# Row sums of a latent attention inverted on partitions: a 128x8 tile between two PE steps, in place of a 128x256 tile

### Which function is being tuned?

```python
scores = jnp.einsum('bhqd,bhkd->bhqk', q, k) * scale
scores = jnp.where(causal[None, None], scores, -jnp.inf)
attn = jax.nn.softmax(scores, axis=-1)
out = jnp.einsum('bhqk,bhkd->bhqd', attn, v)
return out.transpose(0, 2, 1, 3).reshape(Bx, Tx, C) @ W_o
```

### What does the change do?

The row sums of a pair are picked out of the copied output by two products whose stationary side is the output itself (128 rows by 128 queries) and whose moving side is four columns of `pick`, so that they land as 128 queries by 2x4. VectorE inverts this 128x8 tile. Eight products, each with one inverted column (repeated 32 times) as the stationary side and the identity as the moving side, spread the inverses over the four heads' 32 partitions. VectorE multiplies the output with them out of PSUM. The new picking step stands in TensorE's list behind the values of the even units (from u = 2 on), the spreading where the old one stood, and the inversion in VectorE's list ahead of the maxima of the odd units.

```diff
-        rtot = sb("a_rtot", [P, T])
+        rtot = sb("a_rtot", [P, 2, HG])
...
+            def invert_sums(m):
+                dve.wait_ge(s_sq, m + 1)
+                if m >= 1:
+                    dve.wait_ge(s_ps, m)
+                v.reciprocal(rtot[:], pairs[3][:, m % 2, 0:2 * HG].rearrange("p (q j) -> p q j", j=HG)).then_inc(s_rr, 1)
+
             def norm_output(m, parts=1):
...
                 for part in range(parts):
-                    own = slice(part * n, (part + 1) * n)
-                    st.link(v.reciprocal(rtot[:, own], pairs[3][:, m % 2, T + part * n:T + (part + 1) * n]))
                     rows = oT[:, g, b * T + part * n:b * T + (part + 1) * n]
-                    v.tensor_tensor(rows, rows, rtot[:, own], ALU.mult).then_inc(s_on, 1)
+                    v.tensor_tensor(rows, rows, pairs[3][:, m % 2, T + part * n:T + (part + 1) * n], ALU.mult).then_inc(s_on, 1)
...
             for u in range(NU):
+                if u >= 2 and u % 2 == 1:
+                    invert_sums(u // 2 - 1)
                 if u + 2 < NU:
                     maxima(u + 2)
...
             copy_output(NU // 2 - 1)
+            invert_sums(NU // 2 - 1)
...
+            def sums_by_query(m):
+                b, q, g = units[2 * m]
+                pe.wait_ge(s_oc, m + 1)
+                for i in range(2):
+                    mm = pe.matmul(pairs[3][:, m % 2, i * HG:(i + 1) * HG], oT[:, g, b * T + i * P:b * T + (i + 1) * P],
+                                   pick[:, :, 0], start=True, stop=True)
+                mm.then_inc(s_sq, 1)
+
             def spread_sums(m):
-                b, q, g = units[2 * m]
-                pe.wait_ge(s_oc, m + 1)
-                pe.matmul(pairs[3][:, m % 2, T:2 * T], pick[:].rearrange("p j e -> p (j e)"), oT[:, g, b * T:(b + 1) * T],
-                          start=True, stop=True).then_inc(s_ps, 1)
+                pe.wait_ge(s_rr, m + 1)
+                for i in range(2):
+                    for j in range(HG):
+                        mm = pe.matmul(pairs[3][j * HV:(j + 1) * HV, m % 2, T + i * P:T + (i + 1) * P],
+                                       rtot[:, i, j:j + 1].to_broadcast([P, HV]), ident[:, :], start=True, stop=True)
+                mm.then_inc(s_ps, 1)
...
                 unit_values(u)
+                if u >= 2 and u % 2 == 0:
+                    sums_by_query(u // 2 - 1)
...
+            sums_by_query(NU // 2 - 1)
             spread_sums(NU // 2 - 1)
```

More of the change, by code:

```diff
@@ L794, in latent_attention @@
         s_tc = sem("a_probs_transposed_copied")
+        s_sq = sem("a_sums_by_query")
+        s_rr = sem("a_sums_inverted")
         s_ps = sem("a_sums_spread")
@@ L1163, in unit_values, with spread_sums @@
                 mm.then_inc(s_o, 1)
-            def spread_sums(m):
+            def sums_by_query(m):
                 b, q, g = units[2 * m]
                 pe.wait_ge(s_oc, m + 1)
-                pe.matmul(pairs[3][:, m % 2, T:2 * T], pick[:].rearrange("p j e -> p (j e)"), oT[:, g, b * T:(b + 1) * T],
-                          start=True, stop=True).then_inc(s_ps, 1)
+                for i in range(2):
+                    mm = pe.matmul(pairs[3][:, m % 2, i * HG:(i + 1) * HG], oT[:, g, b * T + i * P:b * T + (i + 1) * P],
+                                   pick[:, :, 0], start=True, stop=True)
+                mm.then_inc(s_sq, 1)
+            def spread_sums(m):
+                pe.wait_ge(s_rr, m + 1)
[4 more added lines that the diff above has]
+                mm.then_inc(s_ps, 1)
             def project_rows(i):
```

### What did one profiled run look like?

The page is one execution under the profiler, slowest core; times in us unless marked ns, Lnnn a source line. Parts: engine busy times, 40 slices in busy tenths (PEclk is TensorE's granted clock), DMA queues, the critical chain, the costliest instruction groups (busy, mean ns, idle before and its releaser), DMA issues. The chain is left out here.

```text
span 796.0 us, 14119 instructions
## 1 busy us (share of the span) xinstructions
PE 702.3 (88%) x5348; PEld 390.7 (49%) x5348; DVE 484.6 (61%) x816; ACT 396.8 (50%) x540; POOL 63.3 (8%) x89
## 2 busy tenths in 40 slices
PE   7997988799999999999999999999398887289993
PEld 4664555434344343443434434433256555279993
DVE  3744888679698696996978969800752566310001
ACT  3353233466666666666666666688017562122231
POOL 2450001000000000000000000000531000200001
PEclk9998999999999999999999999999799999579997
DMA  7699547651424323242323240000592000274412
GB/s 209 171 263 273 153 133 185 153 134 40 91 46 76 72 59 84 47 79 52 80 51 80 51 80 1 2 1 2 153 343 71 1 2 0 80 284 163 152 62 66
DMA packets 51800, 80.47 MB, mean 101 GB/s; under 512 B 5756, under 2 KB 34428, under 8 KB 51740
## 3 DMA queue, kind: packets, MB, share of 16 engines
q1 hardware_dynamic: 48480, 70.23, 32.1%
q0 software_dynamic: 3264, 9.44, 5.4%
HBM read 61.57 MB, written 18.09 MB: 100 GB/s over the span
## 5 line engine op out<-in xcount | busy, mean ns | idle before, releaser
L414 DVE TENSOR_REDUCE wq<-bank 128x1 f32<-128x512 f32 x448 | 277.0, 683 | 24.8 <-PE bank L544 24.5
L369 ACT ACTIVATE probs<-score_a 128x1024 f32<-128x1024 f32 x128 | 131.1, 1024 | 71.5 <-PE score_a L634 70.0
L642 PE MATMUL bank<-probs,values 128*17 128x256 f32 x2048 | 160.5, 386 | 0.1
L369 ACT ACTIVATE probs<-score_b 128x1024 f32<-128x1024 f32 x128 | 131.1, 1025 | 57.3 <-PE score_b L634 55.8
L544 PE MATMUL bank<-kst,qst 96*128 96x512 bf16 x448 | 128.7, 384 | 0.0
L634 PE MATMUL score_a<-qst,kst 98*128 98x256 bf16 x512 | 77.6, 273 | 11.5 <-DVE qst L427 8.2
L634 PE MATMUL score_b<-qst,kst 98*128 98x256 bf16 x512 | 77.8, 274 | 2.0 <-ACT probs L369 2.0
L544 PEld LDWEIGHTS bank<-kst,qst 96*128 96x128 bf16 x448 | 29.9, 96 | 90.1 <-DVE wq L414 80.3
L634 PEld LDWEIGHTS score_a<-qst,kst 98*128 98x128 bf16 x512 | 47.1, 98 | 47.3 <-issue 11.7
L576 PE MATMUL bank<-probs,wk 128*128 128x512 f32 x128 | 63.9, 617 | 5.6 <-DMA bk<-in_L_xattn_bk 5.6
L634 PEld LDWEIGHTS score_b<-qst,kst 98*128 98x128 bf16 x512 | 47.0, 97 | 40.0 <-issue 11.9
(11 more groups left out here) (194 smaller groups left out, 618.0 us busy)
## 6 DMA issues: line engine op xcount, KB each, us to landing
w<-in_L_ffn_W SPq DMA_DIRECT2D x19, 1024.0 KB, 6.1
k_parts<-parts SPq DMA_DIRECT2D x32, 384.0 KB, 6.0
kst<-k_parts SPq DMA_DIRECT2D x24, 384.0 KB, 5.0
probs<-in_ctx SPq DMA_DIRECT2D x16, 512.0 KB, 5.5
kst<-k_parts SPq DMA_DIRECT2D x24, 256.0 KB, 5.3
kst<-k_parts POOLq DMA_DIRECT2D x8, 384.0 KB, 5.9
kst<-k_parts SPq DMA_DIRECT2D x24, 128.0 KB, 5.7
kst<-k_parts POOLq DMA_DIRECT2D x8, 256.0 KB, 6.5
```

The source lines that it names most:

```text
L369: act.activation(probs[r][:].rearrange("p h n -> p (h n)"), scores[u % 2], ACT.Exp).then_inc(s_ex, 1)
L414: v.reduce_max(maxes[:, k, c:c + 1], slot[:, :], AXX).then_inc(s_jd, 1)
L642: mm = pe.matmul(acc[32 * j:32 * j + D + 1, :], values[:, i // GROUPS * UNITS + u, i % GROUPS * HG + j, :], probs[u % len(probs)][:, j, :] ...
```

### How long did it take before?

| | |
|---|---|
| time, median of 3 runs | 797.84 us (797.43 to 800.12) |
| time of the profiled execution | 797.93 us |
| its span in the trace | 796.0 us |
| busy PE, DVE, ACT | 702.3, 484.6, 396.8 us |
| granted TensorE clock, mean | 0.958 |
| inversions of 128x256 in the trace (line 934) | 7, 12.3 us, 1752 ns each |
| inversions of 128x128 in the trace (line 934) | 2, 1.9 us, 936 ns each |

### What was expected?

The prediction took a ring of waits between engines, none full, to pace the unit loop at 6.53 us a pair. It summed 797.84 + 3.0 (loop) + 0.2 (attention's end) to about 801.0 us, range 798.3 to 803.0.

### Faster or slower?

Change in run time: +0.56%.

| | before | after |
|---|---|---|
| time, median of 6 runs each | 797.63 us | 802.02 us (799.95 to 802.68) |
| ratio of after to before | | 1.0056, 95% interval 1.0039 to 1.0074 |
| profiled execution; its span | 797.93; 796.0 us | 802.16; 800.3 us |
| busy PE, DVE | 702.3, 484.6 us | 708.3, 472.4 us |
| first transposes of eight to the attention's end | 614.08 to 676.45: 62.37 us | 614.03 to 680.69: 66.66 us |

A forecast was written before the change was run, and what follows sets the result against it.

The forecast's parts named there:

- the attention's end: Last pairs: inversion's time mostly returns, against two more picking steps and one more VectorE round trip; net 0 to 0.6 us lost.
- six picking steps: Unit loop, TensorE's list: six steps ahead of odd units' scores, 0.5 us each, adding 3.0 us.
- a ring of waits: Unit loop: no engine is full; TensorE, VectorE and ScalarE wait for each other, setting 6.53 us a pair.
- the inversion of 1.75 us: Unit loop, VectorE: the 128x256 inversion runs while ScalarE works, off the ring; removing it frees only idle time.
- the strongest way to the other side: Unit loop: even units' maxima, behind the inversion, are on the ring; some 0.7 us a pair returns, near 795.5 us; faster 0.07.
- The price of the picking step: Unit loop, TensorE: four float32 records with full 128x128 weight loads, about 0.12 us each at full clock, 0.5 us a step.
- the inversion's return: Attention's end: the 1.76 us inversion holds up the last copy, and most of that comes back.

The follow-up runs named there:

- the execution of 808.57 us: Longest, profiled execution of the changed kernel with pairs 0 to 5 put back to the old path; median 798.94 us, ratio 1.0001.

### Why was the prediction right, and where a term was off?

- **The forecast.** The prediction put 3.0 us on the loop (six picking steps of 0.5 us on a ring of waits) and 0.2 us on the attention's end, about 801.0 us in all, with a range of 798.3 to 803.0. Measured were 802.02 us, 4.4 us more than before, and in a later session 800.96 us, 3.0 us more. In the traces the six pairs lost 2.68 us, the end 1.43 us and the first pair 0.18 us: the mechanism and its price in the loop were right, and the end was put too low by 1.2 us, of which the 0.3 us too much in the loop made up a part.
- **The main cause.** The greater part of the loss comes from the step that picks the row sums out by query. It stands, in TensorE's list, between the even unit's values and the odd unit's scores, on a ring of waits that paces the pairs: transposes, values, scores, maxima, exponentials, copy of the transposes, next transposes. It lengthened a pair from 6.53 to 6.97 us, 2.7 of the 4.3 us between the two traces. Three runs show it: with the picking issued twice a pair at full clock took 7.43 us; with it moved behind the scores, all work kept, 6.52 us; with the old path kept in the loop and the new one at the end alone a pair took 6.52 us and the kernel 1.0001 (0.9971 to 1.0031) of the time before, against 1.0047 (1.0020 to 1.0074) of the change in the same session. The kernel with the picking moved took 793.73 us, a ratio of 0.9965 (0.9940 to 0.9989) to before; of the 9.6 us between its trace and that of the change the loop makes 2.7 us, the low clock at the end 3.05 us, and the rest lies mostly ahead of the attention, so its total says little of the ring.
- **Off the ring the work was free at full clock.** The prediction held that the inversion of 1.75 us runs in VectorE's idle time, and that the spreading products cost nothing. With the inversion left out of the kernel before a pair took 6.52 us; with the spreading products doubled a pair of the changed kernel stayed at 6.97 us at full clock. So the strongest way to the other side, the even units' maxima behind the inversion being on the ring, is out. In the change itself these maxima started 0.89 us earlier, counted from the scores, and no pair became shorter by it.
- **The price of the picking step** was put at 0.5 us, from the router's similar records at half the clock, which took 0.23 us each; halving that for the full clock came near. It measured 0.45 us on the ring. Four records take 0.52 us of load time at full clock and 0.93 us at half:

```profile
658.27 0.52 PEld L1180 LDWEIGHTS a_bank<-pick,q_rows 128*128 128x128 f32 x4 [0.20 <-issue]
...
665.25 0.93 PEld L1180 LDWEIGHTS a_bank<-pick,q_rows 128*128 128x128 f32 x4 [0.20 <-issue]
```

  The records move four columns each, so it is likely that their weight loads set their length; no run varied the load by itself. The Trainium skill's page "TensorE: Matmul & The Clock Gate", section "LDWEIGHTS (loading the stationary operand)", gives a load as the number of columns over 1.2, in ns, which makes an estimate of 0.43 us for four loads of 128 columns. At full clock the trace comes near it (0.45 us on the ring, 0.52 us of load records); at half the clock the measured 0.93 us is about twice the estimate, and the measurement decides. For the spreading products the estimate by that formula is 27 ns for a load of 32 columns: 16 of their loads took 0.38 us at full clock, 24 ns each.
- **The attention's end** was the mis-sized term: 0 to 0.6 us lost were forecast, 0.2 entered the sum, and 1.43 us were lost in the traces. The step behind it added up the inversion's return, two new picking steps at a lower clock and a round trip to VectorE, and did not ask whether the low stretch of the clock would keep its length. The inversion's return is there: without the inversion the end of the kernel before shrank from 15.36 to 13.82 us. What was not foreseen is that the low stretch itself would be longer. At 665 to 669 and 669 to 673 us the changed kernel was granted 0.53 and 0.62, the kernel before 0.57 and then 1.00 in the like place. The same end instructions took 13.74 us at 1.00 throughout in two other kernels, the one with the picking moved and the one with the spreading doubled; so the low clock costs the change 3.05 us there, and at full clock its end would be 1.6 us shorter than the end measured before, which has a low stretch of its own.
- **The low clock.** The same page of the Trainium skill, section "What's actually happening", describes two states of the clock gate, 1.2 and 2.4 GHz, and says that the gate follows how busy the engine has recently been, on a beat that does not start with the kernel, so that a kernel can differ from run to run. The two levels are what the traces show (1.00 in the pairs, 0.50 from 679 to 683 us of the kernel before). A difference from run to run is not shown at the end: two profiles of the changed kernel agree within 0.02 us there.
- **What stays open** is why the low stretch is as long as it is, and what starts it. The end at full clock was preceded by 0.98 us of TensorE idle time with the picking moved and by 1.68 us with the spreading doubled; where a low stretch began at the end, by 1.97 to 2.12 us. But with the picking doubled the clock fell in three pairs of the loop, and with the spreading doubled in one, behind idle times of 1.14 to 1.58 us as in the change, so idle time alone doesn't tell, and no run varied it by itself.

### What carries over to other kernels?

Where engines wait for each other in a ring, find the ring by what ended each idle time, and price a change by what it puts on the ring, not by the busy time it saves: here the inversions' removal took 12 us from VectorE and gave back 1.5 us, all at the end, and six small picking steps of 0.45 us each cost 2.7 us. Before a step is added to an engine's list, look for the slot in which that engine waits for the ring anyway: the same picking step, a few lines later in the list, took no time from a pair. And compare stretches in the trace rather than totals when a low stretch of the clock may move: here it weighed 3.05 us at the attention's end, and the picking steps 2.7 us.

### What was not expected of the hardware?

- The same instruction sequence at the attention's end took 13.74 us in two kernels and 16.79 and 16.81 us in two profiles of the change, with the granted clock as the only cause that the traces show. Four picking records took 0.61 us busy at full clock and 1.01 us at half, and their weight loads 0.52 and 0.93 us.
- More TensorE work came with a lower clock: with the picking doubled the clock was granted at 0.51 over 7 us and at 0.57 over 8 us inside a loop that the change ran at 1.00 from 622 to 661 us; with the spreading doubled one pair of six was granted 0.63. Whether the added work is the reason is not shown.
- The start of the attention (its first instruction on VectorE) differed by about 3 us between seven profiled executions of kernels whose instructions up to there are the same (560.89 to 563.88 us; 567.46 us in the execution of 808.57 us). Totals that differ by less than that say little without their intervals.
- The inversion's time goes with its columns: 0.21 us for 128x8, 0.94 us for 128x128, 1.75 us for 128x256, while the multiplication of 128x256 took 0.42 us with its factor in SBUF and 0.41 us with it in PSUM.
